# Rounding in float16 instead of float32 in the fixed-point passes of an SSM and FFN block

## The edit

Rounding was done by adding and subtracting 12582912.0 in float32. Now the value plus 1536.0 is written to a float16 tile, whose steps are 1 there, so that the write rounds; the next pass reads float16, subtracts 1536.0 and clips. One clip bound moves into the first pass where there were two passes. The float16 tiles lie on memory that was there: htmp16 on htmp8b, hq16 on hq_sb itself, wq16 on woutq. The weights and biases get the same treatment. The passes for xq now stand directly behind the first layer norm of the block, ahead of the statistics rows of the second layer norm and of the first W1 group, in every turn of the loop.

```diff
--- before.py
+++ after.py
@@ -7,6 +7,7 @@
 
 F32 = mybir.dt.float32
 BF16 = mybir.dt.bfloat16
+F16 = mybir.dt.float16
 AF = mybir.ActivationFunctionType
 ALU = mybir.AluOpType
 BF = ml_dtypes.bfloat16
@@ -25,6 +26,7 @@
 TB = 256
 NTB = NTOK // TB
 MAGIC = 12582912.0
+FOFF = 1536.0
 EPS = 1e-5
 DT_MAX = 10.0
 RATE_EPS = 1e-4
@@ -139,6 +141,11 @@
             for i in range(4)]
     woutq = [sb("woutq_%d" % i, [128, 512], BF16, "A",
                 at=handles["htmp8b"][1] + i * 1024) for i in range(4)]
+    wq16 = [sb("wq16_%d" % i, [128, 512], F16, "A",
+               at=handles["woutq_%d" % i][1]) for i in range(4)]
+    qc16 = sb("qc16", [128, 32], F16, "A", at=handles["woutq_0"][1])
+    htmp16 = sb("htmp16", [128, 4, TB], F16, "B", at=handles["htmp8b"][1])
+    hq16 = sb("hq16", [128, HC, TB], F16, "B", at=handles["hq_sb"][1])
     assert ptr["A"] <= SB_TOP and ptr["B"] <= SB_TOP
 
     with contextlib.ExitStack() as st:
@@ -259,22 +266,24 @@
                                           op0=ALU.add, op1=ALU.mult), inc="vd")
         wait("V", "qw", qw_all)
 
-        def quant_cols(dst, src_ap, postmul):
-            v = op("V", lambda E, s=src_ap: E.tensor_scalar(
-                out=dst[:], in0=s, scalar1=64.0, scalar2=MAGIC,
+        def quant_cols(dst, src_ap, postmul, ncol):
+            t16 = qc16[:, 0:ncol]
+            wait("V", "vd", cnt["vd"], selfdep=True)
+            v = op("V", lambda E, s=src_ap, t=t16: E.tensor_scalar(
+                out=t, in0=s, scalar1=64.0, scalar2=FOFF,
                 op0=ALU.mult, op1=ALU.add), inc="vd")
             wait("V", "vd", v, selfdep=True)
-            v = op("V", lambda E: E.tensor_scalar(
-                out=dst[:], in0=dst[:], scalar1=MAGIC, scalar2=127.0,
+            v = op("V", lambda E, t=t16: E.tensor_scalar(
+                out=t, in0=t, scalar1=FOFF, scalar2=127.0,
                 op0=ALU.subtract, op1=ALU.min), inc="vd")
             wait("V", "vd", v, selfdep=True)
-            v = op("V", lambda E, pm=postmul: E.tensor_scalar(
-                out=dst[:], in0=dst[:], scalar1=-128.0, scalar2=pm,
+            v = op("V", lambda E, t=t16, pm=postmul: E.tensor_scalar(
+                out=dst[:], in0=t, scalar1=-128.0, scalar2=pm,
                 op0=ALU.max, op1=ALU.mult), inc="vd")
             return v
 
-        quant_cols(b1q16, vecs_sb[:, 10:42], 1.0 / 64.0)
-        quant_cols(b2q, vecs_sb[:, 42:50], 16.0 / 64.0)
+        quant_cols(b1q16, vecs_sb[:, 10:42], 1.0 / 64.0, 32)
+        quant_cols(b2q, vecs_sb[:, 42:50], 16.0 / 64.0, 8)
         op("V", lambda E: E.memset(ztmp8[:, 0, 0:1], 0.0), inc="vd")
 
         dbgA_qs = [0]
@@ -337,16 +346,17 @@
                 if i >= 4:
                     wait("V", "qws%d" % si, wqs["oq"][i - 4])
                 s = wstg[si][:, :]
-                v = op("V", lambda E, s=s: E.tensor_scalar(
-                    out=s, in0=s, scalar1=64.0, scalar2=MAGIC,
+                t = wq16[si][:, :]
+                v = op("V", lambda E, s=s, t=t: E.tensor_scalar(
+                    out=t, in0=s, scalar1=64.0, scalar2=FOFF,
                     op0=ALU.mult, op1=ALU.add), inc="vd")
                 wait("V", "vd", v, selfdep=True)
-                v = op("V", lambda E, s=s: E.tensor_scalar(
-                    out=s, in0=s, scalar1=MAGIC, scalar2=127.0,
+                v = op("V", lambda E, t=t: E.tensor_scalar(
+                    out=t, in0=t, scalar1=FOFF, scalar2=127.0,
                     op0=ALU.subtract, op1=ALU.min), inc="vd")
                 wait("V", "vd", v, selfdep=True)
-                v = op("V", lambda E, s=s, o=woutq[si][:, :], pm=pm:
-                       E.tensor_scalar(out=o, in0=s, scalar1=-128.0, scalar2=pm,
+                v = op("V", lambda E, t=t, o=woutq[si][:, :], pm=pm:
+                       E.tensor_scalar(out=o, in0=t, scalar1=-128.0, scalar2=pm,
                                        op0=ALU.max, op1=ALU.mult), inc="vd")
                 wqs["vv"].append(v)
                 wqs["oq"].append(dma("Y", "qws%d" % si, dstap, woutq[si][:, :],
@@ -705,30 +715,25 @@
                         x1_sb[:, 0, :, :], pre=[("vd", apply1_vd)])
                 if debug and t1 == 1:
                     wait("V", "qd", cnt["qd"])
-
-                def emit_xq(_av=apply1_vd, _t1=t1, _p1=p1):
-                    wait("V", "vd", _av, selfdep=True)
-                    xq_vd = None
-                    for half in range(2):
-                        wait("V", "vd", prev_htmp_v[0], selfdep=True)
-                        wait("V", "sd", prev_htmp_s[0])
-                        for j in range(4):
-                            c = half * 4 + j
-                            v = op("V", lambda E, c=c, j=j, p=_p1: E.tensor_scalar(
-                                out=htmp8b[:, j, :], in0=x1_sb[:, p, c, :],
-                                scalar1=MAGIC, scalar2=MAGIC,
-                                op0=ALU.add, op1=ALU.subtract), inc="vd")
-                        wait("V", "vd", v, selfdep=True)
-                        for j in range(4):
-                            c = half * 4 + j
-                            xq_vd = op("V", lambda E, c=c, j=j, p=_p1: E.tensor_scalar(
-                                out=xq_sb[:, p, c, :], in0=htmp8b[:, j, :],
-                                scalar1=127.0, scalar2=-128.0,
-                                op0=ALU.min, op1=ALU.max), inc="vd")
-                        prev_htmp_v[0] = xq_vd
-                    state[_t1]["xq_vd"] = xq_vd
-                if not do2:
-                    emit_xq()
+                wait("V", "vd", apply1_vd, selfdep=True)
+                for half in range(2):
+                    wait("V", "vd", prev_htmp_v[0], selfdep=True)
+                    wait("V", "sd", prev_htmp_s[0])
+                    for j in range(4):
+                        c = half * 4 + j
+                        v = op("V", lambda E, c=c, j=j, p=p1: E.tensor_scalar(
+                            out=htmp16[:, j, :], in0=x1_sb[:, p, c, :],
+                            scalar1=-128.0, scalar2=FOFF,
+                            op0=ALU.max, op1=ALU.add), inc="vd")
+                    wait("V", "vd", v, selfdep=True)
+                    for j in range(4):
+                        c = half * 4 + j
+                        xq_vd = op("V", lambda E, c=c, j=j, p=p1: E.tensor_scalar(
+                            out=xq_sb[:, p, c, :], in0=htmp16[:, j, :],
+                            scalar1=FOFF, scalar2=127.0,
+                            op0=ALU.subtract, op1=ALU.min), inc="vd")
+                    prev_htmp_v[0] = xq_vd
+                state[t1]["xq_vd"] = xq_vd
                 if t1 + 2 < NTB:
                     load_r1(t1 + 2)
             ln2_rows = [None]
@@ -781,22 +786,21 @@
                         free_bank(b, "vd", v)
                     wait("V", "vd", v, selfdep=True)
                     for j in range(4):
-                        v = op("V", lambda E, j=j: E.tensor_scalar(
-                            out=htmp8b[:, j, :], in0=htmp8b[:, j, :],
-                            scalar1=MAGIC, scalar2=MAGIC,
-                            op0=ALU.add, op1=ALU.subtract), inc="vd")
+                        hc = gsub * 4 + j
+                        v = op("V", lambda E, j=j, hc=hc: E.tensor_scalar(
+                            out=hq16[:, hc, :], in0=htmp8b[:, j, :],
+                            scalar1=0.0, scalar2=FOFF,
+                            op0=ALU.max, op1=ALU.add), inc="vd")
                     prev_htmp_v[0] = v
                     wait("V", "vd", v, selfdep=True)
                     for j in range(4):
                         hc = gsub * 4 + j
                         v = op("V", lambda E, j=j, hc=hc: E.tensor_scalar(
-                            out=hq_sb[:, hc, :], in0=htmp8b[:, j, :],
-                            scalar1=127.0, scalar2=0.0,
-                            op0=ALU.min, op1=ALU.max), inc="vd")
+                            out=hq_sb[:, hc, :], in0=hq16[:, hc, :],
+                            scalar1=FOFF, scalar2=127.0,
+                            op0=ALU.subtract, op1=ALU.min), inc="vd")
                     hq_sd = None
                     prev_htmp_v[0] = v
-                    if gsub == 0 and do1:
-                        emit_xq()
                     if gsub == 6 and do3:
                         ln2_bcasts = emit_ln2_rows()
                 state[t2]["hq_vd"] = v
```

## The program it belongs to

```python
def fixed_quant(x, width, frac_width):
    scale = jnp.float32(2.0 ** frac_width)
    imax = jnp.float32(2 ** (width - 1) - 1)
    imin = jnp.float32(-2 ** (width - 1))
    return jnp.clip(jnp.round(x * scale), imin, imax) / scale
ACT_Q, W_Q, BIAS_Q = (8, 4), (8, 6), (8, 6)
def quantized_linear(x, w, b):
    xq = fixed_quant(x, *ACT_Q)
    wq = fixed_quant(w, *W_Q)
    bq = fixed_quant(b, *BIAS_Q)
    return jnp.einsum('bsi,oi->bso', xq, wq) + bq
...
h = quantized_linear(x, w1, b1)          # 1024 -> 4096
h = jax.nn.relu(fixed_quant(h, *ACT_Q))
out = quantized_linear(h, w2, b2)        # 4096 -> 1024
...
x = layernorm(x + ssm(x))
x = layernorm(x + ffn(x))
```

## Where the time went without the edit

| what | value |
|---|---|
| time, median of 2 runs | 3247.27 us (3246.94 to 3247.61) |
| profiled execution, its own time | 3246.46 us |
| its span on the slowest core | 3244.9 us (8 cores: 3234.7 to 3244.9) |
| TensorE matmul busy | 2869.5 us, 88% |
| VectorE busy | 2018.7 us, 62%, 5918 instructions |
| ScalarE busy | 466.5 us, 14% |
| chain that ended last | TensorE 74%, VectorE 17% |
| mean granted TensorE clock | 0.950 to 0.952 of full speed |

### Profiler output for the unedited kernel

The page is one execution under the profiler, slowest core; times in us unless marked ns, Lnnn a source line. Parts: engine busy times, 40 slices in busy tenths (PEclk is TensorE's granted clock), DMA queues, the critical chain, the costliest instruction groups (busy, mean ns, idle before and its releaser), DMA issues.

```text
span 3244.9 us, 56443 instructions; the slowest of 8 cores (3234.7 to 3244.9 us)
## 1 busy us (share of the span) xinstructions
PE 2869.5 (88%) x21120; PEld 2096.6 (65%) x21120; DVE 2018.7 (62%) x5918; ACT 466.5 (14%) x979; POOL 19.5 (1%) x27
## 2 busy tenths in 40 slices
PE   1999999999449999999999999899999989989998
PEld 0444444444227777777777777777777777777776
DVE  0556556556346766677676666667766677776665
ACT  0333233233010011110001111100011110001100
POOL 0000000000000000000000000000000000000000
PEclk9999999999769999999999999999999999999999
DMA  9245445444430010000001000000010000001000
GB/s 139 63 107 130 88 107 130 86 109 117 154 131 8 21 34 21 21 27 21 21 21 34 21 21 25 22 21 21 21 34 21 21 27 21 21 21 34 14 14 27
DMA packets 141595, 161.73 MB, mean 50 GB/s; under 512 B 7808, under 2 KB 122496, under 8 KB 141072
## 3 DMA queue, kind: packets, MB, share of 16 engines
q1 hardware_dynamic: 103568, 109.07, 10.8%
q0 software_dynamic: 21120, 32.28, 6.6%
q10 hardware_dynamic: 16640, 16.78, 2.1%
HBM read 114.85 MB, written 67.11 MB: 56 GB/s over the span
## 4 chain that ended last, share of the span: by engine, by line
PE 74%; DVE 17%; another core or an unknown queue 4%; issue 3%; DVEq 1%; ACT 0%; DMA 0%; ACTq 0%; SPq 0%
PE pb L218 65%; PE pb L215 7%; DVE htmp8b L777 5%; DVE htmp8b L784 3%; DVE hq_sb L792 3%; DVE xq_sb L724 2%; DVE htmp8b L717 2%; PE pb L582 1%; PE pb L587 1%; PE pb L690 1%; DVE x_sb L634 1%; PE pb L679 1%; DVE x_sb L630 1%; DVE ztmp L469 1%
## 5 line engine op out<-in xcount | busy, mean ns | idle before, releaser
L218 PE MATMUL pb<-xq_sb,w1q 128*128 128x256 bf16 x7168 | 961.4, 283 | 117.4 <-DVE htmp8b L777 117.3
L218 PE MATMUL pb<-hq_sb,w2q 128*128 128x256 bf16 x7936 | 937.0, 280 | 71.9 <-DVE hq_sb L792 71.9
L218 PEld LDWEIGHTS pb<-hq_sb,w2q 128*128 128x128 bf16 x7936 | 791.5, 100 | 198.3 <-issue 90.3
L218 PEld LDWEIGHTS pb<-xq_sb,w1q 128*128 128x128 bf16 x7168 | 717.2, 101 | 252.3 <-issue 138.3
L218 PE MATMUL pb<-xb,winT_sb 128*128 128x512 bf16 x1792 | 430.0, 380 | 69.4 <-DMA xb<-xT 66.1
L656 DVE SCALAR_TENSOR_TENSOR r_sb<-pb,b2q,x_sb 128x256 bf16<-128x256 f32 x256 | 123.3, 482 | 587.8 <-PE pb L215 587.7
L777 DVE TENSOR_SCALAR htmp8b<-pb,b1q 128x256 f32<-128x256 f32 x1024 | 425.1, 476 | 42.3 <-DVE hq_sb L792 24.6
L218 PEld LDWEIGHTS pb<-xb,winT_sb 128*128 128x128 bf16 x1792 | 174.4, 98 | 282.5 <-issue 75.8
L215 PE MATMUL pb<-xq_sb,w1q 128*128 128x256 bf16 x1024 | 288.0, 281 | 0.0
L792 DVE TENSOR_SCALAR hq_sb<-htmp8b 128x256 bf16<-128x256 f32 x1024 | 230.7, 289 | 28.1 <-DVE htmp8b L784 0.9
L784 DVE TENSOR_SCALAR htmp8b<-htmp8b 128x256 f32<-128x256 f32 x1024 | 230.7, 289 | 28.1 <-DVE htmp8b L777 0.9
(11 more groups left out here) (91 smaller groups left out, 1635.1 us busy)
## 6 DMA issues: line engine op xcount, KB each, us to landing
outT<-ob SPq DMA_DIRECT2D x32, 1024.0 KB, 4.5
wstg<-w1T SPq DMA_DIRECT2D x64, 256.0 KB, 4.3
xb<-xT POOLq DMA_DIRECT2D x16, 1024.0 KB, 15.6
r1s<-r_sb ACTq DMA_DIRECT2D x16, 1024.0 KB, 7.0
wstg<-w2T SPq DMA_DIRECT2D x64, 256.0 KB, 4.1
r1ld<-r1s SPq DMA_DIRECT2D x32, 512.0 KB, 4.1
w1qs<-woutq SPq DMA_DIRECT2D x64, 128.0 KB, 3.6
w2qs<-woutq SPq DMA_DIRECT2D x64, 128.0 KB, 3.2
```

Source lines behind the costliest of these rows:

```text
L218: E.matmul(o, l, r, **kw))
```

## Measured

Faster: a run takes 3.4% less time than it did.

The kernel with the change takes 3140.05 us (median of 11), the kernel before 3249.63 us (median of 10). The ratio is 0.9659, with a 95% interval of 0.9648 to 0.9669: 3.4% faster. Executions in which one die ran at a lower clock than the other are left out of the ratio.

A forecast was written before the change was run, and what follows sets the result against it. The prediction took VectorE to pace the W1 phases, with its savings coming off the end until TensorE is the limit. Sum: 3247 - 88 (VectorE passes) - 16 (W2 start) = 3143 us, between 3100 and 3205.

The forecast's parts named there:

- 88 us for VectorE's passes: hq and xq passes that read 16-bit: 40 instructions a block, 2.8 us a block, 88 us over 32 blocks.
- zero for the new place of xq: W1 phase: xq ahead of the first group only moves TensorE's wait for a bank to before that group; zero.
- 16 us for a faster start of W2: Where the wait before W2 gets short, its first 31 matmuls may take 3.55 us, not 5.21; 16 us counted.
- zero for the weights: Weight quantization: claimed to be hidden behind TensorE, with nothing for it in the sum.
- The saving an instruction: VectorE passes with 16-bit input and output at 256 columns: streaming twice as fast saves an estimated 69 ns each.
- What VectorE saves comes off one for one, until TensorE is the limit: W1 until W2: VectorE paces at 3.85 us a group, TensorE needs 3.49; VectorE's savings shorten the stretch equally until then.
- The other side: 16-bit passes stay at 289 ns and early xq holds TensorE's statistics banks longer: 3280 us; slower given 0.03.
- the late return of TensorE: W1: early xq holds two statistics banks about 3 us longer, leaving less lead, at 1 us per block.

## Afterwards

### Why the prediction was right

The forecast was 3143 us, from a sum of 88 us for VectorE's passes, zero for the new place of xq, 16 us for a faster start of W2, and zero for the weights. The measured time is 3140.05 us. The cause was the forecast one. That the sum came within 3 us is luck: the gain at VectorE was some 18 us smaller than forecast and the gain in W2 some 20 us larger, and the two errors went against each other.

**The main cause: passes that read float16.** The second pass on each tile of hq (the quantized hidden values) and of xq (the quantized input of W1) took 223 ns instead of 289. Together they cost VectorE 230.7 + 57.7 = 288.4 us before and 162.7 + 40.6 = 203.3 us after, 85.1 us less. VectorE paced the W1 phase, so this came off the end. With float16 on the hq passes alone, xq and weights in float32 and xq in its old place, the kernel had the whole gain: 3147.04 us, ratio 0.9659 (0.9618 to 0.9699). The saving an instruction, forecast as 69 ns from the float32 rows at 256 and 512 columns, was 66 in the trace.

**What VectorE saves comes off one for one, until TensorE is the limit: right, and the limit was met.** With one pass on hq done three times at the end of each block, 2.0 us more of VectorE made the stretch between two W2 phases 2.08 us longer. In the other direction, VectorE saved 85.1 / 32 = 2.66 us a turn, and the stretch got 2.14 us shorter, 70.3 us in all with the part before the first W2. Most of what is missing lies at the pass that empties PSUM: VectorE was idle before it for 53.6 us in place of 42.3, and the pass itself took 429.2 us in place of 425.1. At 3.58 us a group VectorE is nearly as fast as TensorE with 3.49, and a late tile is no longer made up for. The forecast named this limit and took nothing off for it. The loss is for the most part that of the next point and not a second one: with float16 everywhere and xq in its old place, the stretch got 2.50 us shorter of the 2.66.

**The new place of xq, taken as zero: wrong by about 11 us with float16.** In float32 the move alone gave a ratio of 0.9999 (0.9971 to 1.0026), as forecast. With float16, putting xq back in its old place made the stretch 0.36 us shorter (38.40 against 38.76 us), 11 us over 31 turns, by the traces, on all eight cores; VectorE's idle time before the PSUM-emptying pass fell from 53.6 to 45.1 us. In the new place TensorE stops after four W1 tiles in place of ten, and its stop ends with the statistics row that stands on VectorE behind xq; two of the six banks hold those statistics. It comes back with less lead, and the faster VectorE then waits for it. The step that failed is "VectorE does the same work in the same stretch: zero": it held only while VectorE was slower by enough. In the measured times the difference is inside the intervals.

**The start of W2, taken as 16 us: mis-sized, 35.8 us.** The mechanism was right: with a short wait of TensorE before W2, the first matmuls of W2 keep the full clock. In 24 of 32 turns before, W2's first 31 matmuls took over 4.5 us, at a mean granted clock of 0.66 in the one looked at; in the kernel after it was 2 turns, the others taking 3.54 us, at a granted clock of 1.00 in the one looked at. The forecast gave half a microsecond a block, where the phases got 1.1 us shorter. That the wait before W2 does this was shown by the kernel with the tripled pass: the wait went from 0.65 us in most turns to 2.66, all 32 turns began W2 slowly, and W2 lost 45.7 us without any change to its own work.

**The weights, taken as hidden: right.** Their three passes cost VectorE 163.5 us before and 129.3 after, and of the 34 us saved 29 turned into waiting for DMA (before the first pass 22.5 us, then 51.1). The first matmul of the second half starts at 921.79 us, where it started at 922.68, a smaller difference than that between the cores of one execution (915.87 and 924.37 us on two cores of the kernel before).

**The other side did not come.** The forecast's way to a slower kernel, 3280 us, needed the float16 passes to stay at 289 ns. Of its second half, the late return of TensorE at 1 us a block, a third of a microsecond a turn was there.

The sum as measured is 85.1 us of VectorE, less 11.3 us of longer idle time before the PSUM-emptying pass and 4.1 us in that pass, plus 35.8 us in W2, less 0.9 us behind the last W2: 104.6 us, where the two spans differ by 105.3.

### What to carry to other kernels

Where a chain of VectorE passes paces TensorE, look at the type of what each pass reads: making the tile between two passes 16 bits wide sped up only the pass that has 16 bits on both sides (223 ns in place of 289), and rounding by the write to float16 cost nothing extra (289 ns, as before). When the gain shortens a wait of TensorE, look at the matmuls behind that wait as well; here a third of the gain, 35.8 of 105.3 us, came from there. And once two engines come within a few per cent of each other (3.58 and 3.49 us), an order of work that was neutral before may cost.

### What was not expected of the hardware

The length of a stop alone does not tell whether the clock falls. In the kernel after, TensorE stops for 3.0 to 3.6 us early in each of 31 W1 phases, and behind 23 of the stops the next seven matmuls take 0.93 us or less, as they do at full clock (in the kernel before, after 3.6 to 4.2 us, all took 1.25 to 1.65 us). Yet in the kernel with the tripled pass waits of 2.65 us and more before W2 were followed by a slow start, in all 32 turns, and the same trace has W1 stops of 3.2 us behind which seven matmuls took 0.93 us. What decides between them was not tried.
